# Second linear layer of a graph network: one float32 operand in place of two float32r parts

**Profile.** The page is one execution under the profiler, slowest core; times in us unless marked ns, Lnnn a source line. Parts: engine busy times, 40 slices in busy tenths (PEclk is TensorE's granted clock), DMA queues, the critical chain, the costliest instruction groups (busy, mean ns, idle before and its releaser), DMA issues.

```text
span 572.9 us, 8138 instructions
## 1 busy us (share of the span) xinstructions
PE 514.4 (90%) x2761; PEld 439.0 (77%) x2761; DVE 423.3 (74%) x974; ACT 355.6 (62%) x679; POOL 194.6 (34%) x299
## 2 busy tenths in 40 slices
PE   3998999698989999999999999999869998895866
PEld 3787778597988788989987889899657898773546
DVE  3656666787876888778568887775686888877867
ACT  2544755464568666667586666676766777446864
POOL 5402003413310457137003562350033515146941
PEclk9999899798999999999999999999999999998997
DMA  8300020000001110202021101010730000500007
GB/s 233 100 19 2 0 93 18 2 18 1 20 18 38 55 38 37 76 1 74 1 93 54 40 37 57 1 55 1 292 131 18 19 2 20 189 32 0 1 2 293
DMA packets 17838, 31.22 MB, mean 54 GB/s; under 512 B 1498, under 2 KB 6020, under 8 KB 17796
## 3 DMA queue, kind: packets, MB, share of 16 engines
q1 hardware_dynamic: 16804, 30.17, 15.5%
q10 hardware_dynamic: 992, 0.52, 0.3%
HBM read 19.16 MB, written 11.53 MB: 54 GB/s over the span
## 4 chain that ended last, share of the span: by engine, by line
PE 48%; issue 21%; DVE 11%; POOL 9%; ACT 6%; POOLq 3%; DMA 1%; DVEq 0%; ACTq 0%
PE gate_ps L1086 10%; PE gate_ps L1087 9%; PE gate_ps L1088 9%; PE pre_ps L1087 4%; PE pre_ps L1088 4%; PE pre_ps L1086 4%; POOL x_pre L368 3%; PE post_ps L1086 3%; POOL z_back L423 3%; PE post_ps L1088 2%; PE post_ps L1087 2%; POOLq L366 2%; ACT gate L644 2%; ACT gate L634 1%; DVE cell L929 1%
## 5 line engine op out<-in xcount | busy, mean ns | idle before, releaser
L634 ACT ACTIVATE gate<-gate_ps,gate_bias 128x256 f32<-128x256 f32 (+2 forms) x312 | 164.8, 564 | 46.6 <-PE gate_ps L1088 44.9
L1086 PE MATMUL gate_ps<-by_class_hi,wih_hi 128*128 128x256 f32 (+2 forms) x264 | 86.3, 327 | 12.9 <-POOL by_class_lo L387 7.2
L644 ACT ACTIVATE gate<-cell 128x512 f32<-128x512 f32 (+2 forms) x88 | 45.3, 515 | 69.2 <-DVE cell L924 35.9
L1088 PE MATMUL gate_ps<-by_class_lo,wih_hi 128*128 128x256 f32 (+2 forms) x264 | 84.5, 320 | 0.0
L1087 PE MATMUL gate_ps<-by_class_hi,wih_lo 128*128 128x256 f32 (+2 forms) x264 | 84.4, 320 | 0.0
L1086 PEld LDWEIGHTS gate_ps<-by_class_hi,wih_hi 128*128 128x128 f32 x264 | 50.7, 192 | 20.1 <-POOL by_class_lo L387 8.1
L1086 PE MATMUL gate_ps<-hstep_hi,whh_hi 128*128 128x256 f32 (+2 forms) x192 | 60.8, 317 | 0.0
L1087 PE MATMUL gate_ps<-hstep_hi,whh_lo 128*128 128x256 f32 (+2 forms) x192 | 60.7, 316 | 0.0
L1088 PE MATMUL gate_ps<-hstep_lo,whh_hi 128*128 128x256 f32 (+2 forms) x192 | 60.6, 315 | 0.0
L387 POOL TENSOR_TENSOR by_class_lo<-h,by_class_hi 128x256 fp32r<-128x256 f32 (+1 forms) x40 | 35.4, 892 | 58.4 <-ACT by_class_hi L642 58.4
L358 POOL TENSOR_TENSOR ln_pre<-mv_pre,eps 128x4 f32<-128x4 f32 x16 | 5.1, 316 | 144.7 <-DVE mv_pre L796 144.7
(11 more groups left out here) (310 smaller groups left out, 1375.2 us busy)
## 6 DMA issues: line engine op xcount, KB each, us to landing
x_pre<-in_x SPq DMA_DIRECT2D x16, 256.0 KB, 2.7
x<-in_x SPq DMA_DIRECT2D x16, 256.0 KB, 2.8
z_spill<-z_ring SPq DMA_DIRECT2D x8, 512.0 KB, 2.7
z_back<-z_spill SPq DMA_DIRECT2D x8, 512.0 KB, 6.7
x_spill<-x SPq DMA_DIRECT2D x12, 256.0 KB, 2.1
x_back<-x_spill SPq DMA_DIRECT2D x1, 3072.0 KB, 11.0
out<-x_back SPq DMA_DIRECT2D x12, 256.0 KB, 2.1
x<-in_adj SPq DMA_DIRECT2D x1, 1024.0 KB, 6.5
```

The costliest lines, as they stand in the source:

```text
L634: nc.scalar.activation(gate[:, tile_of(g), gt, 0:size], gate_ps[k % GATE_BANKS][:, 0:size], ACT.Tanh if gt == G_GATE else ACT.Sigmoid, bia ...
L644: nc.scalar.activation(gate[:, tile_of(g), G_GATE, 0:size], cell[:, tile_of(g), 0:size], ACT.Tanh)\
L1086: nc.tensor.matmul(ps, w[0], m[0], start=start, stop=False)
L1088: return nc.tensor.matmul(ps, w[0], m[1], start=False, stop=stop)
```

**Timings so far.**

| what | value |
|---|---|
| time, median of 3 runs | 573.43 us (571.85 to 573.59) |
| profiled execution | 574.75 us, span 572.9 us |
| mean granted TensorE clock in the profile | 0.976 |
| busy share of the span: PE, PEld, DVE, ACT, POOL | 90%, 77%, 74%, 62%, 34% |
| chain that ended last: PE, issue, DVE, POOL, ACT | 48%, 21%, 11%, 9%, 6% |

**Reference program.**

```python
def _L0_gnn_ref(x, adj, Wg0, bg0, Wg1, bg1, Wih, Whh, bih, bhh):
    h = relu(einsum('ts,bsh->bth', adj, x @ Wg0 + bg0))
    h = relu(einsum('ts,bsh->bth', adj, h @ Wg1 + bg1))   # h @ Wg1: the layer that the change touches
    for p in range(1, 5):              # windows of p tokens through an LSTM,
        ...                            # the last state of each window goes back into h
    return h

h = maximum(_layernorm(x), 0)          # x: 16 x 512 x 128, adj: 512 x 512, all float32
x = x + _L0_gnn_ref(h, adj, ...)
h = maximum(_layernorm(x), 0)
x = x + _L1_gnn_ref(h, adj, ...)       # a second graph network, with two batch norms
```

**Patch.** The relu of LIN0 is written once, by ACT, as a float32 tile `h1`, and `wg1` is one float32 tile as well. LIN1 takes four float32 matmuls of 128 columns where it took twelve float32r ones; the bias matmul ahead of them stays. DVE writes no low part of `h1` or `wg1`, LIN1 waits for ACT by a semaphore of its own (`h1_ready`), and the count in `pre_lo` goes by three units a batch instead of four.

```diff
-        wg1 = pair("wg1", [P, P])
+        wg1 = sb("wg1", [P, P])
...
-        h1 = [pair(f"h1_{i}", [P, CHUNKS, P], main) for i in range(2)]
+        h1 = [sb(f"h1_{i}", [P, CHUNKS, P], F32, main) for i in range(2)]
...
             def pre_unit(k, q, b, ps, i):                       # ACT
                 act.wait_ge(pre_mm, q + 1)
+                if k == LIN0:
+                    nc.scalar.activation(h1[i][:, :, :], ps[:, :].rearrange("h (p c) -> h c p", c=CHUNKS), ACT.Relu)\
+                        .then_inc(h1_ready, 1)
+                    return
...
-            def pre_unit(k, q, b, ps, i):                       # DVE
-                dve.wait_ge(pre_hi, q + 1)
+            def pre_unit(k, b, ps, i):
+                dve.wait_ge(pre_hi, parts_number(b, k) + 1)
...
                             if splits:
-                                pre_unit(kind, pre_number(n, kind), n, pre_ps, 0)
+                                if kind != LIN0:
+                                    pre_unit(kind, n, pre_ps, 0)
...
             def pre_unit(k, n, ps, i):                          # PE
 
-                if n >= EARLY:
-                    pe.wait_ge(pre_lo, pre_number(n, k))
+                if k == LIN1:
+                    pe.wait_ge(h1_ready, n + 1)
                 elif k != AGG0:
-                    pe.wait_ge(pre_lo, pre_number(n, k - 1) + 1)
+                    pe.wait_ge(pre_lo, parts_number(n, k - 1) + 1)
+                elif n >= EARLY:
+                    pe.wait_ge(pre_lo, 3 * n)
...
                     for c in range(CHUNKS):
-                        last = product(ps[:, c * P:(c + 1) * P], [part[:, c, :] for part in h1[i]],
-                                       [part[:, :] for part in wg1], False, c == CHUNKS - 1)
+                        last = nc.tensor.matmul(ps[:, c * P:(c + 1) * P], h1[i][:, c, :], wg1[:, :],
+                                                start=False, stop=c == CHUNKS - 1)
```

More of the change, by code:

```diff
@@ L261, in build @@
         pre_stats, pre_y, pre_nhi, pre_nlo = (sem(f"pre_{n}") for n in ("stats", "y", "nhi", "nlo"))
-        pre_mm, pre_hi, pre_lo = sem("pre_mm"), sem("pre_hi"), sem("pre_lo")
+        pre_mm, pre_hi, pre_lo, h1_ready = sem("pre_mm"), sem("pre_hi"), sem("pre_lo"), sem("h1_ready")
         x1_in = [sem(f"x1_in{i}") for i in range(PER_ROUND)]
@@ L301, in pre_number, with parts_number @@
             return UNITS.index((n, k)) if n < EARLY else 4 * n + k
+        SPLIT_UNITS = [unit for unit in UNITS if unit[1] != LIN0]
+        def parts_number(n, k):
+            return SPLIT_UNITS.index((n, k)) if n < EARLY else 3 * n + (AGG0, LIN1, AGG1).index(k)
         def prologue_ps(n):
@@ L328, in pre_parts @@
                 return [part[:, :] for part in agg[i]], ps[:, :], ACT.Copy
-            if k == LIN0:
-                return [part[:, :, :] for part in h1[i]], ps[:, :].rearrange("h (p c) -> h c p", c=CHUNKS), ACT.Relu
             if k == LIN1:
@@ L487, in _ @@
                 else:
-                    sp.wait_ge(pre_lo, 4 * BATCHES)
+                    sp.wait_ge(pre_lo, 3 * BATCHES)
                     for b in range(SPILLED):
@@ L548, in rows_hi_parts @@
                     nc.scalar.activation(wg0[0][:, :], wg_raw[:, 0, :], ACT.Copy)
-                    nc.scalar.activation(wg1[0][:, :], wg_raw[:, 1, :], ACT.Copy).then_inc(wg_hi, 1)
+                    nc.scalar.activation(wg1[:, :], wg_raw[:, 1, :], ACT.Copy).then_inc(wg_hi, 1)
                     act.wait_ge(bias_in, 32)
@@ L754, in rows_lo_parts @@
                     dve.wait_ge(wg_hi, 1)
-                    low(wg0[1][:, :], wg_raw[:, 0, :], wg0[0][:, :])
-                    low(wg1[1][:, :], wg_raw[:, 1, :], wg1[0][:, :]).then_inc(wg_ready, 1)
+                    low(wg0[1][:, :], wg_raw[:, 0, :], wg0[0][:, :]).then_inc(wg_ready, 1)
                     dve.wait_ge(rows_hi, 1)
@@ L838, in _ @@
                     normed(i, x_pre[:, i % 2, :], nrm[i % 2], pre_nhi, pre_nlo)
-                else:
-                    pre_unit(kind, pre_number(i, kind), i, prologue_ps(i), i % 2)
+                elif kind != LIN0:
+                    pre_unit(kind, i, prologue_ps(i), i % 2)
             def turned(n, ps):
@@ L1189, in deg_steps @@
                     pe.wait_ge(fix_ready, 1)
-                    pe.wait_ge(pre_lo, 4 * EARLY)
+                    pe.wait_ge(pre_lo, 3 * EARLY)
                     for c in range(CHUNKS):
@@ L1212, in lstm_turn @@
                     n = batch_of(r, chain, sub)
-                    pe.wait_ge(pre_lo, pre_number(n, AGG1) + 1)
+                    pe.wait_ge(pre_lo, parts_number(n, AGG1) + 1)
                     inputs = [part[:, n % PER_ROUND, :] for part in lstm_in]
@@ L1268, in tail_hid @@
                     hid_mms(half, HID_PS[n][half], n % 2)
-            pe.wait_ge(pre_lo, 4 * BATCHES)
+            pe.wait_ge(pre_lo, 3 * BATCHES)
             turn(LATE, TURN_PS[LATE])
```

**Forecast.** PE was taken to set the pace in the three rounds. Gains of 5.2 (rounds), 0.6 (prologue) and 2.4 us (waits) sum to 8.2, less about 1 for other chains: 573.4 - 7.2 = 566.2 us, range 561.0 to 570.5.

**Effect.** Change in run time: -1.2%.

The kernel became faster, from 573.51 us to 565.69 us (medians of six runs each). The ratio is 0.9879, with a 95% interval of 0.9848 to 0.991, which is 5.2 to 8.7 us of 573.51.

What follows compares the result with a forecast made beforehand.

Steps and rivals of the forecast that it cites:

- larger term: LIN1 on PE: loop 0.85 us instead of 1.28 us, giving 5.2 us in the rounds and 0.6 us in the prologue.
- The step from PE's length to the time: In the three rounds, time taken off PE's program should shorten the kernel nearly one for one.
- discounted to a third: Prologue: four LIN1 give 1.7 us of PE, 0.6 us counted, because PE there waits for other engines too.
- The second term: Ahead of LIN1: PE stood 3.9 us in four places for DVE's low part; 0.6 us counted in each, 2.4 us.
- I count nothing for it: DVE time freed elsewhere, some 8 us over twelve batches, lies mostly beside a busy PE and is counted as nothing.
- such chains: Later slots wait for DVE, ACT and POOL chains that don't shorten; about 1 us taken off the gain.
- The other side: PE waits longer at LSTM chains, clock falls in another stretch, some 7 us lost: about 575 us; slower by over 0.3%: 0.04.

**Why the prediction was right.**

It forecast 566.2 us (561.0 to 570.5), and 565.69 us was measured. Its larger term held; of its smaller one the size was about right, but the account behind it was too simple. That the forecast came within 0.5 us is partly luck: the gain is known to about 2 us only, the prologue was counted too low, and a lower clock, which the sum left out, probably took something away.

**The main cause: PE's time for the second linear layer.** The prediction said that PE sets the pace where this layer lies, that four float32 matmuls of 128 columns take 0.85 us where twelve float32r ones take 1.28 us, and that this is worth 5.2 us in the twelve units of the rounds and 0.6 us in the prologue. The loop took 0.81 us. With the shorter loop alone, the low part still made by DVE and still waited for, the kernel took 568.43 us against 573.70 us, a ratio of 0.9906 (0.9874 to 0.9939), so 5.4 us (3.5 to 7.2 us) of a gain that the whole change puts at 6.9 us by its ratio. PE's loops became 0.47 us shorter in sixteen units, 7.5 us in all, so 5.4 us is some 70% of that. And with the loop made 0.89 us longer than in the changed kernel, in all sixteen units, the kernel took 579.33 us against 573.11 us: 12.5 us (some 10 to 15) above the change, out of 14.2 us. The step from PE's length to the time was right. The prologue's units were discounted to a third; in the trace of the longer loop they count whole, 3.6 us for four times 0.89 us.

**Why fewer matmuls win here: the width.** From start to start a float32r matmul of 128 columns takes 0.107 us (1.28 us for twelve), and a float32 one 0.20 us (0.81 us for four): one float32 matmul costs less than two float32r ones, and three of those stand for one exact product. At 512 columns it is the other way round. In the kernel before a float32r matmul of that width takes 0.23 us, so three take 0.69 us, and two float32 ones of that width in the tail, four records, take 1.83 us together (timeline of PE: start us, us, engine, line, operation):

```profile
530.88 0.40 PE L1088 MATMUL gate_ps<-hid_lo,w_hi 128*128 128x512 f32 x1
531.11 1.88 PE L1302 MATMUL gate_ps<-z_back,w_f 128*128 128x512 f32 x4
532.94 0.50 PE L1086 MATMUL gate_ps<-hid_hi,w_hi 128*128 128x512 f32 x1
```

That is 0.91 us for one, so by these figures the same edit would lengthen PE in a layer with 512 columns; no run here made it.

**The second term was about the right size for an incomplete reason.** The prediction counted 2.4 us for PE's four waits on the low part that DVE writes, and nothing for the DVE time set free, because that lies beside a busy PE. With that DVE pass and the wait gone, but twelve matmuls, the kernel took 572.22 us against 573.70 us: about 2 us (0.6 to 3.6 us). But a DVE pass of the same length put back into the changed kernel, one that no engine waits for, took the time to 570.58 us, a ratio to before of 0.994 (0.9911 to 0.997). The step "I count nothing for it" failed: the pass stood ahead of the update of the LSTM's state (`cell`) in DVE's program, and in one step each of the second and third round (rounds 1 and 2, counted from 0) the tanh on ACT sat idle 0.70 to 0.72 us for `cell` with it and 0.25 us without. How large this share is stays open: the kernel with the short loop that kept both the pass and the wait took 568.43 us, less than the one with the unwaited pass, and the intervals of the two ratios (0.9906 and 0.994) overlap. The old pass alone can't cost more than the old pass and the wait together. So, unless this is noise, the pass put back, which reads only SBUF where the old one read PSUM too, brought a cost of its own, or its lower clock did (0.969 to 0.979 in its runs, 0.977 to 0.980 with the pass and the wait). The wait itself shows in one place, in round 0, where PE stood 1.15 us ahead of the second linear layer before the change and not at all after it. In the two traces PE's idle time is the same, 58.5 and 58.7 us: of 3.9 us of waits ahead of this layer 0.2 us are left, but PE waits 2.0 us longer for POOL and 1.6 us longer for another DVE operation. The prediction took off 1 us for such chains.

**The other side.** The prediction feared that PE, done sooner, waits longer and its granted clock falls in one more stretch, at some 7 us. A smaller loss of that kind probably lies in the measured time. In the two profiles the mean granted clock was 0.976 before and 0.973 after; over all runs with a clock on record the changed kernel stood at 0.971 to 0.976 (six runs), the kernel before at 0.970 to 0.983 with a median of 0.979 (33 runs). In one set of 19 runs the kernel before took 575.6 to 578.1 us in its five runs at 0.970 or 0.971, and 571.5 to 574.2 us in its ten at 0.979 or 0.980, some 3.5 us less. By that slope, as an estimate, the change's lower clock goes with about 2 us. That the change causes the lower clock is not shown.

**What to carry to other kernels.**

Where three reduced-precision products stand in for one exact product, compare the two by the start-to-start time at the width in hand: here plain float32 won at 128 columns (0.20 us against three times 0.107 us) and loses at 512 (0.91 us against three times 0.23 us). Where the engine that sets the pace was 97% busy, most of what its program lost or gained went into the kernel's time: 5.4 of 7.5 us when the loop was shorter, 12.5 of 14.2 us when it was longer. Before counting the work of another engine as free, look at what stands behind it in that engine's own program: an operation that nobody waits for can delay the next one that somebody does (here the tanh sat idle 0.7 us in place of 0.25 us).

**What the runs showed that was not expected.**

Slow stretches of TensorE come and go between traces, at the same instructions and behind the same waits. In the profiled execution of before, the windows view shows one behind the 1.15 us wait of round 0 (stretch, length, busy PE, PEld, DVE, ACT and POOL with instructions, PEclk, DMA share, GB/s):

```profile
66.20:67.80 1.60, 1.60 (x13) 1.56 (x14) 0.90 (x2) 1.09 (x2) 0.00 (x0) 1.00 0.00 0
67.80:71.50 3.70, 3.70 (x11) 2.89 (x11) 2.36 (x5) 2.54 (x4) 0.00 (x0) 0.54 0.00 0
```

The granted clock is 0.54, close to the lower of the two levels (1.2 of 2.4 GHz), and the 512-column matmuls stand 0.43 us apart instead of 0.23 us, some 1.5 us lost in nine of them. It would be tempting to charge that to the wait that the change removed. But the kernel with the short loop and the wait kept ran without it there, 0.23 us apart, behind the same 1.15 us (timeline of PE):

```profile
65.92 0.50 PE L1144 MATMUL pre_ps<-bg_row,ones_r 128*128 128x512 f32 x1 [1.15 <-DVE h_lo L748]
66.25 1.05 PE L1146 MATMUL pre_ps<-wg_hi,h_hi 128*128 128x128 f32 x8
67.06 0.48 PE L1087 MATMUL gate_ps<-lstm_in_hi,wih_hi 128*128 128x512 f32 x1
67.38 0.39 PE L1088 MATMUL gate_ps<-lstm_in_hi,wih_lo 128*128 128x512 f32 x1
67.61 0.39 PE L1089 MATMUL gate_ps<-lstm_in_lo,wih_hi 128*128 128x512 f32 x1
```

The clearest place is the start of round 3, which carries no work of the changed layer. In all seven traces PE stands 2.8 us there. In three of them (twelve matmuls and no DVE pass; the short loop with the wait kept; the changed kernel with an unwaited DVE pass over one SBUF operand) the matmuls of 512 columns behind it then stand 0.43 us apart, and some 1.5 us are lost. In the other four, the ones before and after the change among them, they stand 0.23 us apart. The last of the three and, below it, the changed kernel (timeline of PE):

```profile
417.13 0.76 PE L1097 MATMUL gate_ps<-by_class_hi,wih_hi 128*128 128x512 f32 x1 [2.79 <-issue]
417.69 0.63 PE L1098 MATMUL gate_ps<-by_class_hi,wih_lo 128*128 128x512 f32 x1
418.12 0.63 PE L1099 MATMUL gate_ps<-by_class_lo,wih_hi 128*128 128x512 f32 x1
...
415.36 0.47 PE L1093 MATMUL gate_ps<-by_class_hi,wih_hi 128*128 128x512 f32 x1 [2.81 <-issue]
415.67 0.39 PE L1094 MATMUL gate_ps<-by_class_hi,wih_lo 128*128 128x512 f32 x1
415.90 0.39 PE L1095 MATMUL gate_ps<-by_class_lo,wih_hi 128*128 128x512 f32 x1
```

Likewise the first matmuls of the first graph layer, near 13 us, stood 0.43 us apart in the trace of before and 0.23 us in that of after, behind an idle time of 0.97 us in the first and 1.45 us in the second, ahead of anything that the change touches. This stretch and the one at 67.8 us account for about 3.3 us of the 9.6 us by which the LSTM's last step comes earlier in the trace of after; after has one of its own, near 52 to 55 us, of about 1.5 us. 9.6 - 3.3 + 1.5 is 7.8 us, the difference of the medians, but that it meets them to the tenth is chance, as the runs behind the medians have such stretches too. The one at 52 to 55 us needn't be chance: a slow stretch around the first tanh, between 51 and 60 us, is in the traces of all five kernels with float32 matmuls in the layer and in neither of the two with float32r. Whether the change causes it stays open. The Trainium skill, page "TensorE: Matmul & The Clock Gate", section "Part 1: The HAM clock gate (the "warmup" mystery)", says that the number of slow matmuls at a kernel's start varies from run to run. The traces agree for the stretch near 13 us: before, nine gaps between the first matmuls of the first graph layer are 0.42 or 0.43 us, and after, none. A pair of traces alone, with 9.6 us, would have overstated the 7.8 us of the medians by a quarter.
